# Windowed attention of a fused decoder layer: the first select of the next batch moved between the two halves of the mask product

## The diff under test

Select 0 of batch b+1 is issued on VectorE between mask half 0 and mask half 1 of batch b, in place of behind half 1. Its instructions, their waits and all other engines stay as they are.

```diff
             for b in range(-2, B):
                 if there(b):
                     mask_p(b, 0)
+                if there(b + 1):
+                    select(b + 1, 0)
+                if there(b):
                     mask_p(b, 1)
-                for t in range(NK):
+                for t in range(1, NK):
                     if there(b + 1):
                         select(b + 1, t)
```

## The program it belongs to

```python
def _L0_xattn_ref(x, cond, Wq, bq, Wk, bk, Wv, bv, Wo, bo):
    ...
    q = _pointwise(Wq, bq, x)
    k = _pointwise(Wk, bk, cond)
    v = _pointwise(Wv, bv, cond)
    ...
    idx = jnp.arange(T)[:, None] + jnp.arange(W)[None, :]
    k_win = k[:, :, idx].reshape(B, H, hd, T, W)
    v_win = v[:, :, idx].reshape(B, H, hd, T, W)
    dots = jnp.einsum('bhdt,bhdtw->bhtw', qh, k_win) * scale
    attn = jax.nn.softmax(dots, axis=-1)
    out = jnp.einsum('bhtw,bhdtw->bhdt', attn, v_win)
    out = out.reshape(B, C, T)
    return _pointwise(Wo, bo, out)
...
x = x + jnp.tanh(g_xattn[0]) * _L0_xattn_ref(_layernorm(x, axis=-1), ctx_4096, ...)
```

## Where the time went without the edit

| | |
|---|---|
| Median of three runs | 3290.72 us (3285.51 to 3298.68) |
| Profiled execution: its own time, its span | 3291.82 us, 3290.1 us |
| Mean granted TensorE clock, of full speed | 0.976 |
| TensorE busy, share of the span | 3107.4 us, 94% |
| VectorE busy | 1852.3 us, 56% |
| ScalarE busy | 1053.5 us, 32% |
| VectorE mask product (L328), first and last start | 502.8 to 827.7 us, 32 times |
| VectorE select (L336), first and last start | 488.7 to 817.4 us, 256 instructions |
| TensorE and VectorE busy in 630 to 652 us | 21.00 and 18.68 us of 22.00 |

### Profiler output for the unedited kernel

How to read it: one execution, slowest core, us unless ns; L and a number is a source line. 1 busy time by engine, 2 the same in 40 slices (tenths; PEclk the granted TensorE clock), 3 DMA queues, 4 the chain that set the end, 5 groups by cost and what they waited for, 6 DMA issues and landing times. The chain is left out here.

```text
span 3290.1 us, 51992 instructions
## 1 busy us (share of the span) xinstructions
PE 3107.4 (94%) x20493; PEld 2362.6 (72%) x20493; DVE 1852.3 (56%) x2538; ACT 1053.5 (32%) x1555; POOL 708.2 (22%) x587
## 2 busy tenths in 40 slices
PE   7999979989599998999999899999999999999999
PEld 6788855655267785666666678887788888777876
DVE  3111138878688838777777578787666665200000
ACT  2222233332233326554555333333433333200000
POOL 0000020000000004333333355554344442000000
PEclk9999989999799999999999999999999999999999
DMA  5334347676522222222223544444554446643342
GB/s 181 125 114 141 116 140 134 154 184 117 205 71 78 71 97 108 83 86 92 92 92 113 165 156 156 156 156 155 189 164 155 155 159 214 213 149 119 121 143 99
DMA packets 370423, 445.61 MB, mean 135 GB/s; under 512 B 157488, under 2 KB 264624, under 8 KB 367296
## 3 DMA queue, kind: packets, MB, share of 16 engines
q1 hardware_dynamic: 354048, 394.04, 38.1%
q10 hardware_dynamic: 16192, 49.04, 4.1%
HBM read 257.69 MB, written 176.79 MB: 132 GB/s over the span
## 5 line engine op out<-in xcount | busy, mean ns | idle before, releaser
L2762 PE MATMUL g_ps<-g_xs,g_wq 128*128 128x512 f32 x2616 | 627.3, 393 | 0.0
L2762 PEld LDWEIGHTS g_ps<-g_xs,g_wq 128*128 128x128 f32 x2616 | 487.0, 189 | 99.9
L2846 PE MATMUL g_ps<-g_wd,g_h 128*128 128x512 f32 x1536 | 355.5, 392 | 0.0
L2846 PEld LDWEIGHTS g_ps<-g_wd,g_h 128*128 128x128 f32 x1536 | 290.4, 189 | 62.9 <-issue 1.1
L2275 POOL TENSOR_TENSOR g_wq<-g_s,g_wq 128x512 fp32r<-128x512 f32 x168 | 242.8, 1455 | 200.7 <-ACT g_wq L2340 200.7
L2275 POOL TENSOR_TENSOR g_wq<-fe_wt,g_wq 128x512 fp32r<-128x512 f32 x125 | 180.0, 1440 | 238.0 <-ACT g_wq L2336 238.0
L2704 DVE TENSOR_TENSOR g_ta<-g_ps,g_ta 128x1024 f32<-128x1024 f32 x4 | 4.9, 1224 | 375.8 <-PE g_ps L2843 375.8
L1369 PE MATMUL kv_gps<-kv_xh,kv_wh 128*128 128x512 f32 x512 | 205.5, 401 | 1.0 <-DVE kv_xl L1266 1.0
L1369 PE MATMUL kv_gps<-kv_xh,kv_wl 128*128 128x512 f32 x512 | 200.7, 392 | 0.0
L1369 PE MATMUL kv_gps<-kv_xl,kv_wh 128*128 128x512 f32 x512 | 200.7, 392 | 0.0
L1665 ACT COPY a_pt<-a_tps 128x1024 f32<-128x1024 f32 x128 | 129.4, 1011 | 205.6 <-PE a_tps L1821 205.3
(11 more groups left out here) (312 smaller groups left out, 5580.8 us busy)
## 6 DMA issues: line engine op xcount, KB each, us to landing
g_h<-g_hidden SPq DMA_DIRECT2D x176, 256.0 KB, 2.7
g_hidden<-g_h ACTq DMA_DIRECT2D x84, 512.0 KB, 3.6
fe_wt<-g_merged SPq DMA_DIRECT2D x43, 512.0 KB, 4.6
g_merged<-fe_wt SPq DMA_DIRECT2D x40, 512.0 KB, 3.6
kv<-kv_y SPq DMA_DIRECT2D x16, 1024.0 KB, 6.0
early_x<-x SPq DMA_DIRECT2D x32, 512.0 KB, 6.1
g_down<-fe_rows SPq DMA_DIRECT2D x22, 512.0 KB, 6.3
fe_wt<-g_down SPq DMA_DIRECT2D x22, 512.0 KB, 4.4
```

The lines of the kernel that those rows point to most:

```text
L2762: w = pe.matmul(ps[:, bank(u, to), :], wq[q % NQ][:, l, P * k:P * k + P], xs[j][:, r, k, :], start=(first and k == 0 and a == 0), stop=(la ...
L2846: w = pe.matmul(to, tile[:, p % RING, l, cols], wd[f][:, r, os], start=(f == 0 and a == 0), stop=False)
```

## On the chip

Change in run time: -0.33%.

| | before | after |
|---|---|---|
| Median of 19 runs each | 3293.37 us | 3281.84 us (3275.39 to 3288.78) |
| Ratio after to before, 95% interval | | 0.9967 (0.9959 to 0.9976) |
| Profiled execution: its own time, its span | 3291.82, 3290.1 us | 3278.59, 3276.9 us |
| TensorE, VectorE busy | 3107.4, 1852.3 us | 3104.2, 1851.9 us |
| Mean granted TensorE clock | 0.976 | 0.977 |

What follows compares the result with a forecast made beforehand. TensorE and VectorE were taken to bound the windowed attention in turn; 13 rounds x 0.65 us = 8.5 us off 3290.7 gives about 3282 us. Predicted: 3282.5 us, range 3276 to 3291 us.

Steps and rivals of the forecast that it cites:

- only part of the wait would come back: In a steady round, scores 3 start near 633.5, not 634.62; scores 4 near 635.2, not 635.95; about 0.7 us gained.
- The size of a round's gain: In the windowed attention, a round gains about 0.7 us; summed as 13 rounds x 0.65 us = 8.5 us.
- the later mask half costs nothing: Mask half 1 comes 0.6 us later, near 634.7; attend 4 reads it three 1.3 us tiles behind attend 1: no cost.
- the copying of the keys into their block-diagonal tile might eat a part: Key spread, 6.36 us of issue, its start tied to SyncE's queue and the last scores, may eat part; no size given.
- The way to a slower time: Select 0 waits for its copy, holding mask half 1 and attend 4: 1 us in half of 15 rounds, about 3298 us.

## Review

### Why the prediction was right

The prediction was 3282.5 us with a gain of 8.5 us; measured were 3281.84 us and a gain of about 11 us (0.33%, interval 0.24 to 0.41%). The main cause: in 13 of the 15 rounds of the windowed attention the scores of tile 3 waited about 1.0 us on TensorE for the PSUM bank that VectorE frees with select 0, which stood behind both mask halves. With select 0 between the halves a steady round fell from 21.03 to 20.27 us, and the 15 rounds from 322.59 to 312.57 us.

- **That only part of the wait would come back was right, and for the reason given.** The forecast let scores 3 start 1.1 us earlier but tied the round to scores 4, whose bank select 1 frees; select 1 stands behind the delayed mask half and ends when it did before. Measured were 1.18 us for scores 3 and 0.78 us for scores 4. With selects 0 and 1 both in front of mask half 1, the round fell by another 0.45 us to 19.82 us. A third select there changed nothing.
- **The size of a round's gain was set too low.** The prediction's own positions for scores 4 gave 635.95 - 635.2 = 0.75 us, and it called this "about 0.7" and then multiplied 0.65 by 13 rounds. Measured was 0.76 us a round. 13 x 0.76 is 9.9 us, and these 13 rounds gave 9.2 us, since late keys took 0.7 us of it.
- **The closeness of the total was partly luck.** The two profiled spans differ by 13.2 us. Besides the 9.2 us, 2.7 us lie ahead of the rounds, where the code is the same, 0.8 us in the longest round, in which TensorE waited less for input data, 0.1 us in the first round and 0.5 us behind the last. The median of three runs that the forecast started from (3290.7 us) also lay 2.7 us under that of nineteen, and this made up for most of the gain that was set too low.
- **That the later mask half costs nothing was right.** It started 2.20 us after half 0 and not about 1.7 (half of the pair's 3.41 us), and the products that read it did not wait. The limit of this was measured too: with six selects in front of it, attend 4 came 1.60 us late in each round for want of it, and the kernel was 0.2% slower than the one before.
- **That the copying of the keys into their block-diagonal tile might eat a part was right, and the part was small.** Three of the 13 rounds were longer than with half of the keys left out, by 0.7 us in all. The largest share is one round in which scores 0 came 1.07 us late for the keys. It took 20.83 us, 0.56 more than the others; of the rest, 0.43 us is the time for which scores 4 are held up in the other rounds and were not in this one. The idle time that the profile lays to the key DMAs grew much more, from 4.9 to 12.0 us, but all except 1.2 us of the 12.0 us is idle time of the weight loads, most of which held up no matmul.
- **The way to a slower time, select 0 waiting for its copy and holding the mask, exists but did not bite.** In the changed kernel select 0 waited 4.52 us in the longest round and mask half 1 stood behind it. The products that read the mask did not wait for it, as TensorE was held up by the same late data. With select 0 in front of both halves it did bite a little: 0.66 us in the longest round, and 0.18 us in a steady one, for which select 0's copy came too late. That kernel's first round was longer still (21.92 us against 20.18), but there TensorE ran at the lower clock (granted 0.50 from 505.9 to 509.4 us) and waited for no mask.

The Trainium skill says in "Perfetto Trace Analysis", section "Optimization Strategies", that where the matmul engine idles for other engines, the ones that block the critical path are to be optimized. This case agrees, with a limit: scores 3 came 1.18 us earlier (the row gave 1.00 us as idle) and the round got only 0.76 us shorter, since the next wait, that of scores 4, was for a select in the same queue.

### What to carry to other kernels

When two engines pass a small ring of buffers, look at the order in which the one that frees them does its work: an operation of 0.6 us that frees a buffer is worth placing in front of one of 1.7 us that nobody needs yet. The gain is not the wait that vanishes but the distance to the next tie, so work out the next two or three consumers as well; here two early selects gave 1.2 us a round, one 0.76, and six lost time. Whatever is moved to the front must be ready there, or it holds what stands behind it.

### What the runs showed that was not expected

- With half of the keys left out, 8.9 us of the waits that the profile lays to the key DMAs vanished, and the 15 rounds took 0.3 us less. The waits were those of the weight loads, mostly with no matmul held up behind them. The length of each round tells more than the sum of waits, and more than the sum of the rounds too: in that sum 0.7 us gained by the keys and 0.7 us lost in the longest round cancelled.
- A load of 3 MB for the next stage, issued in the middle of the rounds, cost one round 8.5 us. Moved six rounds later, in a kernel with two early selects, it took 7.7 us from the rounds, and about 2 us turned up again behind them. Both edits together gave 0.65%, twice what the change gave.
- The clock can spoil the comparison of a single round. The first round of one kernel took 21.92 us against 20.18, all of it in products that ran at a granted clock of 0.50 to 0.61 in place of 1.00.
- Kernels with the same code up to the first reduction reached it between 492.4 and 497.7 us. A change of 6 us inside the rounds is plain in the trace and cannot be told by the medians.
